# Four-layer graph network: one-hots of places stored by an earlier pass and loaded in the attention passes, and three of eight edge pairs gathered without accumulation

**Profile.** How to read it: one execution, slowest core, us unless ns; L and a number is a source line. 1 busy time by engine, 2 the same in 40 slices (tenths; PEclk the granted TensorE clock), 3 DMA queues, 4 the chain that set the end, 5 groups by cost and what they waited for, 6 DMA issues and landing times. The chain is left out here.

```text
span 4006.1 us, 53382 instructions
## 1 busy us (share of the span) xinstructions
PE 3036.0 (76%) x11623; PEld 2116.3 (53%) x11623; DVE 2834.0 (71%) x7343; ACT 1996.4 (50%) x5861; POOL 2550.2 (64%) x2236
## 2 busy tenths in 40 slices
PE   5667673777777838878758788888878688888883
PEld 3445452454444525555534566666753466666662
DVE  4556556555553647777764799999986599999996
ACT  3444453111111423333342678787871378788885
POOL 4777772777773047777701888888740687787870
PEclk8777865989998956666669899999989899999996
DMA  4655444777775234444515999999954899999992
GB/s 140 137 131 131 132 127 101 235 230 231 230 230 130 66 104 132 132 132 132 114 46 165 198 212 199 214 198 212 199 111 153 197 205 207 200 208 199 211 192 76
DMA packets 368822, 661.09 MB, mean 165 GB/s; under 512 B 62674, under 2 KB 165059, under 8 KB 368516
## 3 DMA queue, kind: packets, MB, share of 16 engines
q0 software_dynamic: 176384, 406.78, 48.9%
q1 hardware_dynamic: 188020, 247.08, 19.4%
q10 hardware_dynamic: 4112, 3.83, 0.3%
HBM read 582.15 MB, written 75.33 MB: 164 GB/s over the span
## 5 line engine op out<-in xcount | busy, mean ns | idle before, releaser
L1743 POOL DMA_INDIRECT t_kv<-kv_tab,srcT x664 | 1034.3, 1558 | 361.8 <-issue 181.6
L1328 POOL DMA_INDIRECT grow<-h_tab,srcT x440 | 420.0, 954 | 198.0 <-issue 102.4
L1955 PE MATMUL bank<-t_kv,t_oh 128*128 128x260 f32 x1760 | 492.5, 404 | 69.5 <-ACT t_oh L1888 64.1
L484 POOL DMA_INDIRECT grow<-h_tab,srcT x440 | 421.4, 958 | 164.8 <-issue 91.2
L783 POOL DMA_INDIRECT grow<-x_tab,srcT x440 | 417.3, 948 | 153.6 <-issue 92.1
L1926 PE MATMUL bank<-we,t_aT 128*128 128x256 f32 x1760 | 496.9, 420 | 19.0 <-DMA t_aT<-attrT_tab 18.0
L1937 PE MATMUL bank<-H,t_ohT 128*128 x1760 | 477.3, 396 | 17.0 <-DVE t_ks L1783 17.0
L1909 ACT ACTIVATE t_kv<-t_kv 128x64 f32<-128x64 f32 x1760 | 461.6, 333 | 0.3 <-DVE t_kv L1799 0.3
L1831 DVE TENSOR_TENSOR acc<-acc,bank 128x260 f32 x880 | 361.6, 411 | 59.2 <-PE bank L1955 54.6
L918 PE MATMUL bank<-grow,oh 128*128 128x272 f32 x880 | 299.6, 451 | 136.6 <-DMA grow<-x_tab,srcT 87.5
L1955 PEld LDWEIGHTS bank<-t_kv,t_oh 128*128 128x128 f32 x1760 | 317.7, 195 | 159.2 <-ACT t_oh L1888 84.5
(11 more groups left out here) (401 smaller groups left out, 5254.4 us busy)
## 6 DMA issues: line engine op xcount, KB each, us to landing
t_aT<-attrT_tab SPq DMA_DIRECT2D x110, 512.0 KB, 8.4
lob<-lo_tab SPq DMA_DIRECT2D x110, 256.0 KB
arow<-in_edge_attr SPq DMA_DIRECT2D x440, 64.0 KB
attrT_tab<-aT SPq DMA_DIRECT2D x55, 512.0 KB
t_lob<-lo_tab SPq DMA_DIRECT2D x110, 256.0 KB
grow<-h_tab,srcT POOLq DMA_INDIRECT x880, 2.8
t_kv<-kv_tab,srcT POOLq DMA_INDIRECT x880, 6.6
kv_tab<-kv SPq DMA_DIRECT2D x8, 1290.0 KB, 5.3
```

What stands on the lines that cost most here:

```text
L484: nc.gpsimd.indirect_dma_start(out=grow[:, t % RA, :], out_offset=None, in_=h_tab, in_offset=bass.IndirectOffsetOnAxis(ap=srcT[:, t:t + 1] ...
L1328: nc.gpsimd.indirect_dma_start(out=grow[:, t % R2, :], out_offset=None, in_=h2_tab, in_offset=bass.IndirectOffsetOnAxis(ap=srcT[:, t:t + 1 ...
L1743: nc.gpsimd.indirect_dma_start(out=kv[:, u, :], out_offset=None, in_=kv_tab, in_offset=row, compute_op=ALU.add).then_inc(g_ready[u], 16)
L1955: nc.tensor.matmul(PS[4 + t % WIN3][:, 0:LHW], oh[:, t // HB % 2, t % HB, :], kv[:, t % UB, F:KVW], start=True, stop=True).then_inc(produc ...
```

**Old kernel.**

| what | value |
|---|---|
| time, median of 3 | 4013.69 us (4004.93 to 4013.87) |
| profiled execution: its own time, its span | 4007.92 us, 4006.1 us |
| busy shares of the span: PE, DVE, ACT, POOL | 76%, 71%, 50%, 64% |
| `aggregate1`, window 820 to 920 us | PE 78.25, DVE 57.43, ACT 13.68, POOL 75.61 us busy; DMA share 0.76, 234 GB/s |
| `attend(1)`, window 2400 to 2500 us | PE 86.88, DVE 92.43, ACT 79.58, POOL 80.35 us busy; DMA share 0.99, 204 GB/s |
| `attend(2)`, window 3400 to 3500 us | PE 84.12, DVE 91.72, ACT 77.63, POOL 79.44 us busy; DMA share 0.97, 208 GB/s |
| gathers of `aggregate1` in 720 to 1180 us | 368, of 948 ns each; POOL idle before them 112.2 us: 76.8 issue, 35.4 a ring slot that PE had yet to read |
| matmuls L918 on them, same window | TensorE idle before them 113.6 us, 68.6 of it until a gather landed, 42.4 until VectorE's sum |

**Computes.**

```python
q = (x @ Wq + bq).reshape(n, H, C)                # H = 4 heads, C = 64
k = (x @ Wk + bk).reshape(n, H, C)
v = (x @ Wv + bv).reshape(n, H, C)
e = (edge_attr @ We + be).reshape(-1, H, C)
k_j = k[src] + e
q_i = q[dst]
alpha = jnp.einsum('ehc,ehc->eh', q_i, k_j) / sqrt(C)
... # softmax of alpha over the edges of each destination
msg = (v[src] + e) * alpha[..., None]
out = jax.ops.segment_sum(msg, dst, num_segments=n) + x @ Ws + bs
```

**Patch.** In `aggregate1`, ScalarE loads the destinations of each group (broadcast, bf16, 256 KB), makes the one-hots of places in two instructions, `relu(1 - |p - lo|)`, and stores them (f32, 512 KB a group) in a new table `place_tab`. The ring of gathered rows there goes from 32 tiles to 24. In both `attend` passes `ohT` is loaded from that table (512 KB a group, three slots) in place of the load of destinations (256 KB a group) and VectorE's comparison. Plain pairs are three of eight, not two.

```diff
+        place_tab = dram("place_tab", [P, EA * P])
@@ aggregate1
+            RA1 = 24
-                grow = held(scope, "grow1", [P, RA, AC])
+                grow = held(scope, "grow1", [P, RA1, AC])
+                lo_b = held(scope, "lob1", [P, HB * P], BF16)
+                places = held(scope, "places1", [P, 2, HB * P])
...
+                        def load_destinations(g):
+                            nc.scalar.dma_start(lo_b[:, :], lo_tab[g * HB * P:(g + 1) * HB * P].unsqueeze(0).broadcast_to([P, HB * P])).then_inc(lo_in, 16)
+
+                        def place_destinations(g):
+
+                            act.wait_ge(lo_in, (g + 1) * 16)
+                            if g >= 2:
+                                act.wait_ge(place_out[g % 2], g // 2 * 16)
+                            nc.scalar.activation(places[:, g % 2, :], lo_b[:, :], ACT.Abs, bias=iota_p[:, 0:1], scale=-1.0).then_inc(apart, 1)
+                            act.wait_ge(apart, g + 1)
+                            nc.scalar.activation(places[:, g % 2, :], places[:, g % 2, :], ACT.Relu, bias=ones[:, 0:1], scale=-1.0).then_inc(placed, 1)
+                            if g + 1 < NH:
+                                load_destinations(g + 1)
+
+                        def store_places(g):
+                            act.wait_ge(placed, g + 1)
+                            nc.scalar.dma_start(place_tab[:, g * HB * P:(g + 1) * HB * P], places[:, g % 2, :]).then_inc(place_out[g % 2], 16)
+
+                        load_destinations(0)
                         for half in range(2):
                             take_transposed(0, half)
                         for g in range(NH):
                             if g + 1 < NH:
                                 take_transposed(g + 1, 0)
+                            place_destinations(g)
...
                             if g + 1 < NH:
                                 take_transposed(g + 1, 1)
+                            store_places(g)
...
@@ plain
-            return p % 8 in (4, 6)
+            return p % 8 in (4, 5, 6)
@@ attend
-                ohT = held(scope, f"{tag}_ohT", [P, 2, HB * P])
-                lo_b = held(scope, f"{tag}_lob", [P, 3, HB * P], BF16)
+                ohT = held(scope, f"{tag}_ohT", [P, 3, HB * P])
...
                             if g >= 3:
-                                sp.wait_ge(oht_ready, g - 2)
-                            sp.dma_start(lo_b[:, g % 3, :], lo_tab[g * HB * P:(g + 1) * HB * P].unsqueeze(0).broadcast_to([P, HB * P])).then_inc(lo_in[g % 3], 16)
+                                sp.wait_ge(q_ready, 4 * (g - 2))
+                            sp.dma_start(ohT[:, g % 3, :], place_tab[:, g * HB * P:(g + 1) * HB * P]).then_inc(oht_in[g % 3], 16)
...
-                        def places(g):
-                            dve.wait_ge(lo_in[g % 3], (g // 3 + 1) * 16)
-                            if g >= 2:
-                                dve.wait_ge(q_ready, 4 * (g - 1))
-                            nc.vector.tensor_scalar(ohT[:, g % 2, :], lo_b[:, g % 3, :], iota_p[:, 0:1], None, ALU.is_equal).then_inc(oht_ready, 1)
...
-                        places(0)
...
-                            if p % 4 == 1 and (p + 3) // 4 < NH:
-                                places((p + 3) // 4)
...
                             if p % 4 == 0:
-                                pe.wait_ge(oht_ready, g + 1)
+                                pe.wait_ge(oht_in[g % 3], (g // 3 + 1) * 16)
```

More of the change, by code:

```diff
@@ L765, in aggregate1 @@
             gh_out = [sem(f"a1_gh_out{u}") for u in range(2)]
+            place_out = [sem(f"a1_place_out{u}") for u in range(2)]
+            lo_in, apart, placed = [sem("a1_" + n) for n in "lo_in apart placed".split()]
             WIN1 = 3
+            RA1 = 24
             AC = F + NREL
             with ExitStack() as scope:
-                grow = held(scope, "grow1", [P, RA, AC])
+                grow = held(scope, "grow1", [P, RA1, AC])
                 oh = held(scope, "oh1", [P, 2, HB, P])
@@ L780, in _ @@
                         for t in range(ET):
[L781 to L784, removed]
+                            if t >= RA1:
+                                pool.wait_ge(products, t - RA1 + 1)
+                            nc.gpsimd.indirect_dma_start(out=grow[:, t % RA1, 0:F], out_offset=None, in_=x_tab,
+                                                         in_offset=bass.IndirectOffsetOnAxis(ap=srcT[:, t:t + 1], axis=0)).then_inc(g_ready[t % RA1], 16)
                     @block.sync
@@ L814, in one_hots @@
                         def one_hots(g):
-                            s0 = g * HB % RA
+                            s0 = g * HB % RA1
                             if g >= 2:
@@ L878, in _ @@
                                 take_transposed(g + 1, 1)
+                            store_places(g)
+                        for u in range(2):
+                            act.wait_ge(place_out[u], (NH + 1 - u) // 2 * 16)
                         act.wait_ge(at_ready, 2 * NH + 1)
@@ L914, in _ @@
                                 t = g * HB + u
-                                pe.wait_ge(g_ready[t % RA], gathered(t, RA))
+                                pe.wait_ge(g_ready[t % RA1], gathered(t, RA1))
                                 if t >= WIN1:
                                     pe.wait_ge(added, t - WIN1 + 1)
-                                nc.tensor.matmul(PS[t % WIN1][:, 0:AC], oh[:, g % 2, u, :], grow[:, t % RA, :], start=True, stop=True).then_inc(products, 1)
+                                nc.tensor.matmul(PS[t % WIN1][:, 0:AC], oh[:, g % 2, u, :], grow[:, t % RA1, :], start=True, stop=True).then_inc(products, 1)
                                 if u % 4 == 3 and g + 1 < NH:
@@ L929, in _ @@
                                     nc.tensor.transpose(PS[6][:, 0:P], afix[:, :], ident[:, :]).then_inc(at_ready, 1)
-            gathers_done(ET, RA)
+            gathers_done(ET, RA1)
         def finish1():
@@ L1715, in attend @@
             tag = f"t{layer}"
-            names = "lo_in0 lo_in1 lo_in2 at_in0 at_in1 at_in2 oht_ready oh_ready e_ready filled q_ready q_used sums_done msg_ready act_ready products added zeroed k_added v_added dve act".split()
-            (lo_in0, lo_in1, lo_in2, at_in0, at_in1, at_in2, oht_ready, oh_ready, e_ready, filled, q_ready, q_used, sums_done, msg_ready, act_ready,
+            names = "oht_in0 oht_in1 oht_in2 at_in0 at_in1 at_in2 oh_ready e_ready filled q_ready q_used sums_done msg_ready act_ready products added zeroed k_added v_added dve act".split()
+            (oht_in0, oht_in1, oht_in2, at_in0, at_in1, at_in2, oh_ready, e_ready, filled, q_ready, q_used, sums_done, msg_ready, act_ready,
              products, added, zeroed, k_added, v_added, dv, ac) = [sem(f"{tag}_{n}") for n in names]
-            lo_in, at_in = (lo_in0, lo_in1, lo_in2), (at_in0, at_in1, at_in2)
+            oht_in, at_in = (oht_in0, oht_in1, oht_in2), (at_in0, at_in1, at_in2)
             edge_pairs, place = edge_order()
@@ L1936, in queries @@
                                 u = (2 * p + v) % HB
-                                mm = nc.tensor.matmul(PS[2 + p % 2][:, v * F:(v + 1) * F], ohT[:, g % 2, u * P:(u + 1) * P],
+                                mm = nc.tensor.matmul(PS[2 + p % 2][:, v * F:(v + 1) * F], ohT[:, g % 3, u * P:(u + 1) * P],
                                                       H[:, ds(blocks[u], 1), :].rearrange("p b f -> p (b f)"), start=True, stop=True)
```

**Predicted.** VectorE and the DMA engines were taken to bound the attention passes, GpSimd's gathers the second layer's pass. 22 us lost there less 10 gained gave +12, 4026 us; range 3972 to 4075 us.

**Outcome.** The kernel needs nearly the same time, 0.23% more.

The changed kernel took 4020.47 us (median of 26 runs, 4006.14 to 4032.74), the kernel before 4011.29 us (27 runs, 4004.93 to 4018.64): ratio 1.0023, 95% interval 1.0015 to 1.0030, or 9 us more. The profiled execution of the changed kernel has a span of 4020.3 us. Its runs spread over 27 us, those of the kernel before over 14.

The account below looks back on a forecast made before the run.

Parts of the forecast that it names:

- 22 us lost in the second layer's pass: Second layer's pass: 43 MB more traffic raises the DMA share from 0.75 to about 1.0; later gathers cost 22 us.
- 10 gained in the attention passes: Attention passes: each estimated 5 us shorter, as the DMA engines stay as full as they were.
- VectorE's balance: Each attention pass: 43 us of comparisons leave, 37 us of additions come; with waits, net about zero to 6 us less.
- The waits in the forecast: VectorE in each attention pass: some 5 us of load waits leave, 8 us of waits for edge terms come.
- two full resources: Each attention pass: VectorE, busy 92 of 100 us, and the DMA engines, share 0.97 to 0.99, are both full.
- the DMA engines as a full resource: Each attention pass: larger loads of places cost 46 us, rows turned plain return some 40; DMA engines stay as full.
- The other side: Attention passes: dearer accumulating rows, VectorE's queue relieved, up to 29 us a pass; total near 3975 us; chance 0.33 faster.
- the 51 of the forecast: DMA price from queue q1 in an attention pass, 51 engine-us a megabyte, also applied to the second layer's new traffic.

**Why the prediction was right, and which of its terms were not.**

**The total held, in part by luck: two large effects cancel and a small one stays.** Forecast were 4026 us, 12 more, as 22 us lost in the second layer's pass and 10 gained in the attention passes, with chances of 0.42 for slower and 0.25 for within 0.3%. Measured were 9 us more (ratio 1.0023, 1.0015 to 1.0030): slower beyond the noise, but within 0.3%, the outcome that had been given the least chance. The main cause: in the attention passes the time follows VectorE's work, and the change takes away about as much as it adds. Loading the places instead of comparing on VectorE is worth 54 us (with two plain pairs of eight the kernel took 3963.9 us, ratio 0.9885, against 1.0020 with only the second layer's pass changed); the third plain pair of eight, with two additions on VectorE each, costs 55 us (1.0023 against 0.9885). Either has an error of some 9 us; the attention passes of the profiled runs give 53.5 and 45.6 us. What is left is the 8 us that the second layer's pass costs (ratio 1.0020, 1.0009 to 1.0031, alone). How the 9 us divide is less sure than their sum. By the run times the pass costs 8 us and the attention passes change by 1, 5 either way. In the profiled runs the pass is 15 us longer on average, 577.5 us in five profiles with its new traffic against 562.9 in three without, and the attention passes are 8 us shorter. Either way one half of the argument for the 10 us, that the DMA engines weigh as much as VectorE, did not hold.

**VectorE's balance was right.** Forecast was zero to 6 us less work a pass. On the page its busy time falls from 2834.0 to 2820.3 us for both passes, 7 us each. The removed comparisons took 85 us in both passes; the 54 additional plain pairs at 685 + 680 ns are 74 us. The waits in the forecast were 5 us less a pass for the destinations' loads, which was right (10.5 us in both passes are gone), and 8 us more for edge terms; those rose by 3 (24.9 to 31.7 us in both).

**That VectorE's time is what counts was left undecided, and the runs decide for it.** The prediction named two full resources, VectorE at 92 of 100 us and the DMA engines with a share of 0.97 to 0.99. (The share was 0.99 in both windows; the 0.97 given for the second is the column beside it, the granted clock.) With 118 us of comparisons put back on VectorE whose result nobody reads and which wait for nothing, the kernel went from 3963.9 to 4026.6 us, while the DMA traffic stayed the same. One us of VectorE's work was worth 0.57 us there, 0.64 for the removed comparison (54 / 85), 0.75 for the third plain pair in its place (55 / 74) and 0.6 with the plain pairs spread out (45 / 76). With errors of some 10 us on each of these times the four do not differ. That the third pair costs by its additions on VectorE is inferred from this agreement; the pair also takes copies from ScalarE and time from GpSimd, and no run added the additions alone. Why not all of the work shows in the time was not tried; with less work VectorE's busy share falls slightly, from 92.4 to 91.3 of 100, so part of what is freed becomes idle time there.

**The step that failed: the DMA engines as a full resource.** The prediction took their share near 1 for a limit, weighed 46 us of larger loads a pass against 40 us given back by plain rows, and derived from "as full as they were" that a pass gains 5 us. The sizes were fair: the gathers' queue fell from 77.7% to 73.2% of 800 us, 36 us, and the loads' queue rose from 18.8% to 22.3%, 28 us in place of 46. But the DMA engines do not set the pace. With two plain pairs the engines had the larger loads and none of the relief, and that was the fastest kernel of all, with 9% more bytes a pass (14.4 on some 161 MB) in 3% less time, at a DMA share of 1.02 to 1.04 and 228 to 238 GB/s, where the kernel before had 0.98 to 1.01 and 200 to 211. The Trainium skill, in "Perfetto Trace Analysis", section Identifying the Most-Contended Engine, says to judge DMA by HBM utilization, that is by the bytes moved, rather than by occupancy, because 16 engines make occupancy misleading; the runs agree, 1.0 was no ceiling. The same section uses occupancy for VectorE, and there it pointed to the right engine, at 92.4 of 100. Read this way, the third plain pair, which trades DMA time and ScalarE's copies for VectorE's, goes the wrong way; the prediction lacked that.

**The other side, as the prediction put it, was refuted.** It was that accumulating rows are dear enough for plain ones to relieve the queue that VectorE waits for. The change did relieve the queue, by 36 us in 800, and VectorE's waits for gathered rows stayed where they were, 28.1 us in 800 against 28.9.

**The second layer's pass: right in sign, too large, and by another wait.** Forecast were 22 us from gathers that land later, and perhaps from the shorter ring. Measured were 8 (4 either way), and 15 on average in the profiled runs. The ring of 24 alone cost nothing (ratio 0.9992), and ScalarE's instructions with that ring but with a single load and no stores cost nothing (0.9991), so it is the 43 MB of destinations and one-hots. ScalarE's queue took 21.9% of 16 engines for 36.2 MB in 480 us, 0.219 x 16 x 480 / 36.2 = 46 engine-us a megabyte, near the 51 of the forecast, but the DMA share only went from 0.74 to 0.89 (680 to 1200 us), as the other two queues together took less beside it (74.8% before and 68.8% after in 720 to 1200 us, the gathers' own 37.6% and 33.7%). The gathers kept their pace: the last one was issued at 1241.1 us in place of 1241.7. What came late were the edge attributes, which TensorE transposes between the sums: its wait for them rose from 28.6 to 109.5 us. Most of this was hidden, since rows gathered meanwhile were ready afterwards and its waits for gathers fell from 71.8 to 0.9 us in 720 to 1200 us; the last wait, 18.27 us, had no more gathers behind it and lengthened the pass.

It differs from run to run, and the pass is as long as its last attribute load is late. Without the traffic the last of these loads was issued at 1218.0 to 1222.0 us in the three profiles, and the pass took 562 to 564 us. With it, the last load was issued at 1226.5, 1236.5, 1241.4, 1251.9 and 1253.2 us, and the pass took 565, 575, 578, 583 and 586 us. The stage behind it took 190 to 199 us in all of them, the kernels without the traffic included, so its 7 us more in the changed kernel's profile are not put down to the change. Whether the stores, the loads or their issue from a second queue make the attributes late was not tried.

**A side effect not foreseen, and not explained:** three plain pairs in a row (places 4, 5, 6 of eight) took 10 us more than three spread out (1, 4, 6): 4003.4 us, ratio 0.9998 (0.9984 to 1.0012) against 1.0023, in separate sessions. In a row, TensorE waited 82.3 us for ScalarE's one-hots, spread 47.6, but with two plain pairs, the fastest kernel, 76.5; and the profiled attention passes are no shorter with the pairs spread (1717.3 against 1715.3 us).

**What to carry to other kernels.**

When a change bundles a saving and a cost, size each on the engine that sets the pace and run them apart: here 54 us gained and 55 lost looked like a change that does nothing, and the saving without the cost made the fastest kernel, 1.2% under the one before. To find that engine, put work on it that nobody waits for: here 118 us of such work on VectorE cost 67 us, while DMA engines with a share of 1 took more bytes in less time. Where a stage feeds several consumers from the same DMA engines, look at its last loads, since here a delay that was hidden in the middle was paid there.

**What the runs showed of the hardware that was not expected.**

- The mean busy share of the DMA engines is no fraction of a capacity: it was 1.02 to 1.04 at 228 to 238 GB/s with two plain pairs of eight and 0.98 to 1.01 at 200 to 211 GB/s before, in stretches with the same kinds of transfers but larger loads.
- Doubling the bytes of a load cost less than double: with 512 KB of places in place of 256 KB of broadcast destinations a group, 14.4 MB more in the same 18592 packets, the loads' queue took 22.3% in place of 18.8% of 800 us, (0.223 - 0.188) x 16 x 800 / 14.4 = 31 engine-us a megabyte, where its average had been 51.
- VectorE's comparison of 1024 elements a partition, bf16 in and f32 out, took 773 ns on average (734 to 1041); one of 512 elements whose input was a 128-element row repeated four times took 538 ns, more than half of it.
